# A graph layer with routed experts: whole scaled rows scattered to expert slots in DRAM, in place of a slot table and a gather

## The diff under test

A scattered row is now the scaled row itself (256 numbers) with the row's number, two weights and the first choice's expert mark behind it, 260 numbers in all. It is written once for each of the row's two slots. A tile is read from its slots in DRAM in four transfers of 32 partitions; the four numbers behind each row are read apart, on ScalarE's queue. The table of slots, its three loads, the gathers, the regrouping store and the separate store of scaled rows are gone. `norms` writes in place, one tile further down in the same buffer. Slots that no row fills in an expert's last tile are written by `pads`.

```diff
 # SyncE
-            def store(t, u, h):
-                sp.wait_ge(f_gat[u], 16 * h + 16)
...
-                sp.dma_start(by_row[u].rearrange("j p c -> p j c"), xs[:, u, :].rearrange("p (j c) -> p j c", j=4)
-                             ).then_inc(f_st[u], 16)
             def load(t, u, h):
-                sp.wait_ge(f_st[u], 16 * h + 16)
                 if not (isinstance(t, int) and t < 2):
-                    sp.sem_inc(s_held, 1)
                     sp.wait_ge(f_x, t - 1)
                     sp.sem_inc(s_held, 1)
-                sp.dma_start(xr[:, u, :], by_chunk[u]).then_inc(f_ld[u], 16)
+                col = sp.value_load(tc[0:1, ds(t, 1)], min_val=0, max_val=COLS - 1)
+                for j in range(4):
+                    sp.dma_start(xr[32 * j:32 * j + 32, u, :].rearrange("p (i c) -> p i c", i=4),
+                                 by_chunk[ds(col, 1), j, :, :, :].rearrange("t b i c -> (t b) i c")).then_inc(f_ld[u], 16)
...
+                if u == 13:
+                    sp.wait_ge(s_scat[0], 32 * RANGES[0][1])
+                    load(0, 0, 0)
+                    load(1, 1, 0)
                     fetch_w1(1, 1)
...
             def step_w(s, u, h):
                 fetch_w1(s + 2, u)
-                load(s + 3, 1 - u, h + 1 + u)
-                store(s + 4, u, h + 2)
+                load(s + 4, u, h + 2)
 # POOL
             def scatter(first, last):
...
                         pool.wait_ge(s_idx, r + 1)
-                        if r:
-                            pool.wait_ge(l_tab[r - 1], 16)
-                        else:
-                            pool.wait_ge(s_dummy, 16 * 5)
+                        pool.wait_ge(b_xf, RANGES[r][1])
                     nc.gpsimd.indirect_dma_start(out=slots[:, :], out_offset=bass.IndirectOffsetOnAxis(ap=slot_i[:, t, k:k + 1], axis=0),
-                                                 in_=pay[:, t, k, :], in_offset=None).then_inc(s_scat, 16)
+                                                 in_=x4[:, t, :], in_offset=None).then_inc(s_scat[r], 16)
+            def pads():
+                pool.wait_ge(s_pads, 1)
+                for e in range(NE):
+                    nc.gpsimd.indirect_dma_start(out=slots[:, :], out_offset=bass.IndirectOffsetOnAxis(ap=pad_i[:, e:e + 1], axis=0),
+                                                 in_=blank, in_offset=None).then_inc(s_scat[2], 16)
...
-            for j in range(2):
-                pool.wait_ge(b_outd[j], stored(21, j))
-            pool.wait_ge(b_xf, 21)
-            load_slots(0)
             inverse_spreads2(12)
-            for j in range(2):
-                pool.wait_ge(b_xfd[j], stored(RANGES[0][1], j))
...
+            inverse_spreads2(13)
+            scatter(done, done + 6)
+            done += 6
+            inverse_spreads2(14)
+            scatter(done, done + 6)
+            done += 6
...
-            FILL = {1: (13, 0), 3: (14, 8), 5: (14, 6)}
-            for t in range(6):
-                gather(t, t % 2, t // 2, 0)
...
+            for t in range(0, 34):
+                add(t, t % 2)
                 r = 1 if done < 2 * RANGES[1][1] else 2
-                more = min(2 * RANGES[r][1] - done, 2)
...
+                more = min(2 * RANGES[r][1] - done, 3)
+                scatter(done, done + more)
+                done += more
+                if t == 33:
+                    pads()
 # ScalarE
             def norms(u):
...
-                if u >= 2:
-                    act.wait_ge(b_xfd[u % 2], 16 * (u // 2))
+                act.wait_ge(b_outd[u % 2], 16 * (u // 2 + 1))
                 for t in range(a, b):
-                    nc.scalar.activation(xf[:, u % 2, t - a, :].rearrange("p (j h c) -> p h j c", j=4, h=NK),
+                    if t:
+                        act.wait_ge(b_xf, t)
+                    nc.scalar.activation(x4[:, t, 0:C].rearrange("p (j h c) -> p h j c", j=4, h=NK),
...
+            def behind(t, u):
+                if not (isinstance(t, int) and t < 2):
+                    act.wait_ge(f_yw, t - 1)
+                    act.sem_inc(s_held, 1)
+                col = act.value_load(tc[0:1, ds(t, 1)], min_val=0, max_val=COLS - 1)
+                act.dma_start(ex4[:, u, :], by_tile[ds(col, 1), :, C:SLOT].rearrange("t p c -> (t p) c")).then_inc(f_ex[u], 16)
+
             def step_f(t, u, last=False):
...
                 gelu(t, u, expert(t))
+                behind(t, u)
 # VectorE, at the end of place
-                link(nc.vector.reciprocal(pay[:, a:b, 0, 1], den[:, 0:n]))
-                nc.vector.tensor_tensor(pay[:, a:b, 1, 1], ex[:, 0:n], pay[:, a:b, 0, 1], ALU.mult).then_inc(s_idx, 1)
+                link(nc.vector.reciprocal(den[:, 0:n], den[:, 0:n]))
+                link(nc.vector.tensor_tensor(ex[:, 0:n], ex[:, 0:n], den[:, 0:n], ALU.mult))
+                dve.wait_ge(b_lg, len([v for v in range(NU) if UNITS[v][0] < b]))
+                link(nc.vector.tensor_copy(x4[:, a:b, C].bitcast(i32), ids[:, a:b]))
+                link(nc.vector.tensor_tensor(x4[:, a:b, C + 1], den[:, 0:n], ex[:, 0:n], ALU.subtract))
+                link(nc.vector.tensor_copy(x4[:, a:b, C + 2], ex[:, 0:n]))
+                nc.vector.tensor_copy(x4[:, a:b, C + 3], dd[:, 0, 0:n]).then_inc(s_idx, 1)
```

More of the change, by code:

```diff
@@ L35 @@
 COLS = NE * NT + 1
+SLOT = C + 4
 assert all(128 * k <= 2 * P * b - NE * (P - 1) + P - 1 for k, (_, b) in zip(LAT[1:3], RANGES))
@@ L49, in sb @@
             return ctx.enter_context(nc.sbuf_tensor(name, shape, dt))
-        X = sb("X", [P, NT * XE])
-        xe = X[:, :].rearrange("p (t c) -> p t c", c=XE)
+        X = sb("X", [P, (NT + 1) * XE])
+        xe = X[:, XE:(NT + 1) * XE].rearrange("p (t c) -> p t c", c=XE)
+        x4 = X[:, 0:NT * XE].rearrange("p (t c) -> p t c", c=XE)[:, :, 2:2 + SLOT]
         KX = sb("KX", [P, 2 * NT * C])
@@ L85, in gps_layer @@
         below, desc, br_sb = kall[:, 6024:6152], kall[:, 6152:6160], kall[:, 6160:6168]
-        pay = kall[:, 6168:6364].rearrange("p (t k c) -> p t k c", k=2, c=2)
+        ids = kall[:, 6168:6217].bitcast(i32)
+        pcol = kall[:, 6217:6218]
+        pad_e, pad_r, pad_b, pad_m, pad_d = (kall[:, a:a + NE] for a in (6224, 6240, 6248, 6256, 6272))
+        pad_n, pad_i = (kall[:, a:a + NE].bitcast(i32) for a in (6264, 6232))
         slot_i = kall[:, 6364:6462].bitcast(i32).rearrange("p (t k) -> p t k", k=2)
         valid, junk_at = kall[:, 6462:6463], kall[:, 6463:6464]
-        blank = kall[:, 6464:6464 + 2 * (COLS // 3)]
+        blank = kall[:, 6464:6464 + SLOT]
         ones = kall[:, 6726:6854]
@@ L112, in gps_layer @@
         mv, rsr, lnrs = sb("mv", [P, NT, 2]), sb("rsr", [P, NT, 2]), sb("lnrs", [P, NT])
[L113 removed]
+        var2, rs2, nb = mv[:, :, 0], kall[:, 8124:8222].rearrange("p (t k) -> p t k", k=2), mv[:, :, 1]
         edges_i = sb("edges_i", [P, NT * 2], i32)
[L115 to L116 removed]
+        bnst = kall[:, 2400:2424].rearrange("p (u c) -> p u c", u=4)
+        lg = HGS[:, :, :].rearrange("p u c -> p (u c)")[:, 736:896].rearrange("p (j c) -> p j c", j=8)
         wr_sb, wre = sb("wr_sb", [P, NK, NE]), sb("wre", [P, NK, LX])
@@ L133, in gps_layer @@
         xq = RING[:, 2304:2304 + 2 * C].rearrange("p (u c) -> p u c", u=2)
-        w1_tile = (GM[:, :, :].rearrange("p t c -> p (t c)")[:, 0:2048], X[:, 5400:5400 + NK * HID])
+        w1_tile = (GM[:, :, :].rearrange("p t c -> p (t c)")[:, 0:2048], X[:, 0:NK * HID])
         hidT = HGT[:, 0:4, :].rearrange("p g c -> p (g c)").rearrange("p (u c) -> p u c", u=2)
-        xat = [0]
+        xat = [3072]
         def xtake(n):
             xat[0] += n
-            return X[:, xat[0] - n:xat[0]]
+            return kall[:, xat[0] - n:xat[0]]
         NR = max(b - a for a, b in RANGES)
@@ L153, in gps_layer @@
         JM = max(LISTS)
-        ge, gd = (xtake(JM * NE)[0:1, :] for _ in range(2))
+        ge, gd = HGS[:, :, :].rearrange("p u c -> p (u c)")[0:1, NE * NT:NE * NT + JM * NE], RING[0:1, 0:JM * NE]
         ev, cv = (xtake(JM)[0:1, :] for _ in range(2))
[L156 to L162, removed]
+        assert xat[0] <= 5120
+        b2_all = kall[:, 0:NE * C]
         gm = GM[:, :, :].rearrange("p t c -> p (t c)")
         flng_sb, flnb_sb, b1_sb = gm[:, 2048:2064], gm[:, 2064:2080], gm[:, 2080:2144]
-        idx = gm[:, 2196:2200].bitcast(i32)
+        ex4 = gm[:, 2160:2168].rearrange("p (u c) -> p u c", u=2)
+        idx, wt = gm[:, 2196:2198].bitcast(i32), gm[:, 2168:2172].rearrange("p (u c) -> p u c", u=2)
         half = sb("half", [P, 1])
@@ L192, in gps_layer @@
             "b", "gate out sg og proj x2 var va va2 rs rr nb lg xf")
[L193 to L198, removed]
+        b_outd = sems("b", "outd0 outd1")
+        s_r, s_chosen, s_pos, s_posc, s_diff, s_exp, s_idx, s_list, s_dummy, s_mask, s_held, s_blank, s_pads = sems(
+            "s", "r chosen pos posc diff exp idx list dummy mask held blank pads")
+        s_scat, l_br = sems("s", "scat0 scat1 scat2"), sems("l", "br")[0]
```

(198 more changed lines are left out.)

41 lines of the change are left out of this document (14 added, 27 removed).

## The computation

```python
edge_index = jnp.stack([src, dst])
xn = _layernorm(x, axis=-1)                                  # x: 6250 x 256, fp32
x = x + gnn(xn, edge_index, ...) + mix(xn[None], ...)[0]     # graph part and linear attention
# the routed part, on the layer norm of the new x
xt = _layernorm(x)
logits = xt @ Wr + br                                        # 8 experts
probs = softmax(logits)
top_p, top_idx = jax.lax.top_k(probs, 2)
weights = top_p / top_p.sum(axis=-1, keepdims=True)
xn = (xt - mean(xt)) * rsqrt(var(xt) + 1e-5)
xe = xn[None] * ln_g[:, None, :] + ln_b[:, None, :]          # per expert
h = gelu(einsum('end,edh->enh', xe, W1) + b1)                # 256 -> 1024
y = einsum('enh,ehd->end', h, W2) + b2                       # 1024 -> 256
out = x + sum over the two chosen experts of weights * y
```

## Where the time went without the edit

| what | value |
|---|---|
| time, median of 3 runs | 1100.24 us (1098.5 to 1101.88) |
| time of the profiled execution | 1099.51 us |
| its span | 1097.7 us |
| TensorE (PE) busy | 1043.0 us, 95% of the span |
| VectorE, ScalarE, POOL busy | 366.7, 494.2, 576.1 us |
| DMA moved | 213.17 MB |
| 300 to 320 us: PE busy, granted clock | 19.19 of 20.00 us, 1.00 |
| 320 to 340 us: PE busy, granted clock | 5.64 of 20.00 us, 0.65 |
| 340 to 360 us: PE busy, granted clock | 15.59 of 20.00 us, 0.83 |
| 600 to 900 us: PE busy, granted clock, DMA share | 300.00 of 300.00 us, 1.00, 0.78 |

### Profiler output for the unedited kernel

The page is one execution under the profiler, slowest core; times in us unless marked ns, Lnnn a source line. Parts: engine busy times, 40 slices in busy tenths (PEclk is TensorE's granted clock), DMA queues, the critical chain, the costliest instruction groups (busy, mean ns, idle before and its releaser), DMA issues.

```text
span 1097.7 us, 25005 instructions
## 1 busy us (share of the span) xinstructions
PE 1043.0 (95%) x6224; PEld 908.8 (83%) x6225; DVE 366.7 (33%) x1158; ACT 494.2 (45%) x1423; POOL 576.1 (52%) x582
## 2 busy tenths in 40 slices
PE   7999989996984999999999999999999999999996
PEld 6667867553554999999999999999999999999995
DVE  5562577576752552121111111111111111111111
ACT  2656641244644655444444444444444444444441
POOL 2654868784746766776764444443343334444422
PEclk9999989898987999999999999999999999999998
DMA  9333112364486777778778877777777778777772
GB/s 288 110 88 101 52 51 74 122 200 154 166 293 187 230 224 201 235 229 237 225 224 237 235 229 223 224 223 224 221 221 219 224 229 229 225 223 223 224 210 33
DMA packets 150632, 213.17 MB, mean 194 GB/s; under 512 B 77120, under 2 KB 130368, under 8 KB 136000
## 3 DMA queue, kind: packets, MB, share of 16 engines
q1 hardware_dynamic: 121888, 176.26, 50.7%
q0 software_dynamic: 27456, 36.39, 15.0%
q10 hardware_dynamic: 1248, 0.08, 0.1%
HBM read 164.01 MB, written 48.66 MB: 194 GB/s over the span
## 4 chain that ended last, share of the span: by engine, by line
PE 77%; DMA 6%; POOL 6%; DVE 5%; issue 4%; ACT 2%; SPq 0%; DVEq 0%; POOLq 0%; ACTq 0%
PE bank L1456 32%; PE bank L1467 31%; PE bank L1244 7%; PE bank L1365 3%; POOL RING L479 3%; POOL RING L482 2%; DMA GM<-w_in 1%; PE bank L1239 1%; DMA regroup<-RING 1%; DMA RING<-x4p,GM 1%; DMA al_table<-KX 1%; DMA X<-slots 1%; DVE X L937 1%; ACT KX L701 1%; DMA rows_out<-X 0%
## 5 line engine op out<-in xcount | busy, mean ns | idle before, releaser
L760 ACT ACTIVATE HGT<-bank,GM 128x128 f32<-128x128 f32 x840 | 228.0, 382 | 365.7 <-PE bank L1456 361.5
L1467 PE MATMUL bank<-KX,HGT 128*128 x1680 | 379.9, 379 | 0.2 <-ACT HGT L760 0.2
L1467 PEld LDWEIGHTS bank<-KX,HGT 128*128 128x128 f32 x1680 | 311.5, 190 | 38.2 <-issue 0.4
L539 POOL DMA_INDIRECT rows_out<-RING,GM x105 | 167.8, 1598 | 269.5 <-DMA rows_out<-RING,GM 121.4
L1456 PEld LDWEIGHTS bank<-RING,GM 128*128 128x128 f32 x1696 | 198.8, 193 | 19.6 <-issue 17.1
L1456 PE MATMUL bank<-RING,GM 128*128 128x128 f32 x1696 | 199.8, 277 | 15.2 <-issue 14.0
L1456 PEld LDWEIGHTS bank<-RING,X 128*128 128x128 f32 x1664 | 193.8, 192 | 2.9 <-issue 0.3
L1456 PE MATMUL bank<-RING,X 128*128 128x128 f32 x1664 | 194.3, 275 | 0.0
L1187 DVE TENSOR_TENSOR RING<-bank,X 128x256 f32<-128x256 f32 x105 | 44.6, 425 | 365.8 <-issue 244.5
L527 POOL DMA_INDIRECT RING<-x4p,GM x105 | 105.2, 1002 | 87.8 <-POOL GM L524 72.9
L726 ACT ACTIVATE RING<-RING,GM 128x128 f32<-128x128 f32 x210 | 108.3, 639 | 24.4 <-DVE RING L1154 24.1
(11 more groups left out here) (236 smaller groups left out, 834.8 us busy)
## 6 DMA issues: line engine op xcount, KB each, us to landing
GM<-w_in SPq DMA_DIRECT2D x53, 1024.0 KB
X<-w_in SPq DMA_DIRECT2D x52, 1024.0 KB, 5.2
regroup<-RING SPq DMA_DIRECT2D x105, 128.0 KB
RING<-regroup SPq DMA_DIRECT2D x105, 128.0 KB
KX<-w_in SPq DMA_DIRECT2D x8, 1024.0 KB, 6.7
xt_table<-KX SPq DMA_DIRECT2D x7, 1036.0 KB, 4.8
X<-x_in SPq DMA_DIRECT2D x6, 896.0 KB, 11.0
rows_out<-X SPq DMA_DIRECT2D x7, 512.0 KB, 3.8
```

Source lines behind the costliest of these rows:

```text
L539: nc.gpsimd.indirect_dma_start(out=out, out_offset=bass.IndirectOffsetOnAxis(ap=idx[:, 2 + u:3 + u], axis=0), in_=yw[:, u, :], in_offset=N ...
L760: last = nc.scalar.activation(hidT[:, u, c * P:(c + 1) * P], bank[4 + 2 * u + c // HC][:, ds(c % HC * P, P)], ACT.Gelu, bias=b1_sb[:, ds(e ...
L1467: mm = nc.tensor.matmul(bank[1 + u][:, 0:C], hidT[:, u, c * P:(c + 1) * P], w2_all[:, ds(e * (2 * HC * C) + c * C, C)], start=(c == 0), st ...
```

## Forecast, written ahead of the run

POOL's order was taken to bound the passage into the expert stage, TensorE the pace after it. Tile 2 starting near 349 instead of 357.0 gains 8 us, scaling may cost a microsecond: 1092.5 us, 1085 to 1101.

## Measured

Change in run time: -0.77%.

| | before | after |
|---|---|---|
| time, median (lowest to highest) | 1100.01 us (1098.5 to 1101.88) | 1091.77 us (1090.33 to 1092.63) |
| ratio of the times, 95% interval | | 0.9923 (0.9904 to 0.9942) |
| time of the profiled execution, its span | 1099.51, 1097.7 us | 1092.63, 1090.8 us |
| TensorE, VectorE, ScalarE, POOL busy | 1043.0, 366.7, 494.2, 576.1 us | 1042.8, 399.2, 509.4, 451.8 us |
| DMA moved | 213.17 MB | 191.83 MB |

The changed kernel is 8.2 us faster. First its timeline through the passage from the second stage into the expert stage; the rows answer to the earlier trace rows: VectorE's scaling steps behind the last three powers (L977), the end of the placement (L1058), the first of the six scatters (L472), and TensorE's first product of tile 0, second product of tile 0 and first product of tile 2.

The account below looks back on a forecast made before the run.

Parts of the forecast that it names:

- the one cause that the forecast counted: Passage into the expert stage: POOL's program order holds VectorE back, with waits of 5.62 and 8.60 us.
- The step that failed: Passage into the expert stage: of 14.2 us of VectorE's waiting some 11 go; tile 2 starts 8 us earlier.
- The second placement: Ahead of the expert stage: the last placement, which ended at 341.9, ends near 331.
- Six scatters ahead of the last power: POOL, second range: they wait for the placement and take 8 us, the power 1.5, so about 340.5.
- A scatter of whole rows: On POOL: costs no more than a small one, 979 ns and a gap of 0.36 us each.
- the forecast's way to a slower kernel: POOL ahead of the last power: 1598 ns per scatter, 17 us over 28 scatters, 1109 us; chance of slower 0.11.
- Tile 0's second product: TensorE, entering the expert stage: starts about 5 us behind the last power, takes 3.7; tile 2 starts near 349.
- Nothing was to be gained in the expert stage and at the end: Expert stage: TensorE busy all 300 us from 600 to 900, so lighter queues save nothing; the end stays.

## Afterwards

### Why the prediction came true in its time, and only half in its reasons

The kernel was forecast at 1092.5 us and measured at 1091.77, where the kernel before took 1100.01. The time was met partly by luck: the one cause that the forecast counted would have gained nothing alone, and the change took away a second one, which the forecast did not count, in the same step.

- **The main cause.** The passage into the expert stage became 7.1 us shorter (43.2 to 36.2 us from a mark in the last but two unit to the start of tile 2), and that needed both parts of the change. With POOL's powers moved ahead alone, in the old kernel, the time was 1.0026 of before (1.0011 to 1.0041) and the passage 45.5 us. With the short way of the data alone (rows read straight from their slots), POOL held on the same events as before, it was 0.9957 (0.9940 to 0.9973) and the passage 42.0. With both, on the same chip as the held kernel, it was 0.9900 (0.9879 to 0.9922) and the passage 36.1. Taking away that hold on POOL is worth 6.3 us, but only once SyncE no longer waits for gathers and regrouping stores.
- **The step that failed.** The prediction put the whole gain down to POOL's order: drop POOL's table load and gathers, 11 of VectorE's 14.2 us of waiting go, and after what six scatters give back, tile 2 starts 8 us earlier. With the old way of the data that is not so. With the order alone changed those waits fell to 3.5 us, yet TensorE waited 5.10 us ahead of tile 2 for weights that SyncE asked for late, since it waited 9.0 us for a regrouping store. The prediction priced gather, store and reload only in the steady expert stage, where they cost nothing, and left them out of the passage, where they ended together with POOL's powers. The profile had it: SyncE's waits for the regrouping store were 12.5 us in one group, and TensorE's last wait ahead of tile 2, though of only 0.70 us, was for the weights.
- **The second placement (experts and slots for the second range of tiles) was to end near 331.** It ended at 330.8.
- **Six scatters ahead of the last power were to give 8 us back.** VectorE waited 8.39 us there, and the power was done at 339.8, forecast at 340.5. With that power raised ahead of the scatters, the passage is 3.4 us shorter in the profile, so not all of the 8 us lies on the path: TensorE then waits 1.66 us for the next tile's rows.
- **A scatter of whole rows was to cost POOL no more than a small one.** It took 978 ns against 979; so the forecast's way to a slower kernel, 1598 ns for each scatter, did not come about.
- **Tile 0's second product was to take 3.7 us and tile 2 to start near 349.** These terms were too small: the product began 6.2 us after the last power (339.8 to 346.0), which was estimated at 5, and it took 5.40 us, after TensorE had waited 4.5 us for the GELU, with a granted clock of 0.83 from 340 to 350 us. Tile 2 started at 351.27.
- **Nothing was to be gained in the expert stage and at the end.** From tile 2's start to the end of the span it was 740.7 us before and 739.5 after, about 1 us less, though the DMA share fell from 0.78 to 0.69: TensorE was busy for 300.00 of 300 us in both.

One thing stays open. With the short way alone the kernel is 4.7 us faster than before, while in its two profiles the passage is only 0.2 and 1.3 us shorter (43.0 and 42.0 against 43.2) and the part behind it 0.9. The rest would lie ahead of the mark, but the mark itself lies between 312.0 and 316.7 us in the profiled executions, too wide for a single profile to tell. And the short way was tried alone only by such waits on like events, not with the old table load and gathers themselves on POOL, which could not stay once the data no longer goes through them; since those events come earlier on the short way, the hold made VectorE wait 7.5 us ahead of the placement, not 14.2. The 6.3 us are the price of this hold.

### What to carry to other kernels

Where a stage starts, follow every engine's program that feeds it, the DMA-issuing one too: an idle row names the release that came last for that engine, not the one that would have held it next. Before a wait is priced at its full length, ask what the engine would have met behind it; here taking away 10.7 of 14.2 us of VectorE's waiting was worth nothing while SyncE's waits for the old way of the data stayed (12.5 us for regrouping stores in the kernel before). And a transfer moved back in a shared queue comes to stand ahead of something else: with the bias load behind the store, the store landed 5.2 us after its issue in place of 9.9, but tile 2 started 8.2 us after its weights were asked for in place of 5.8.

### What the runs showed of the hardware

- A 128 KB store from SyncE's queue landed 2.8 us after its issue with little ahead of it, 5.2 us behind two stores of 384 and 512 KB, and 8.8 and 9.9 us behind these two and a 1 MB load. The Trainium skill (DMA: Bandwidth & Descriptors, "Queues, rings and completion order") says that SyncE's transfers share one row of rings and that each DMA engine consumes a ring's descriptors in order. The four stores agree with it, and so do the landings in the kernel before: the load, the two stores and the small store behind them landed in the order of their issue, at 346.1, 347.5, 349.1 and 349.6.
- An indirect scatter of 128 rows of 1040 bytes held POOL 978 ns, one of 128 rows of 8 bytes 979 ns.
- Tile 0's first product, after TensorE had stood idle for 9.0 to 18.1 us, took between 5.30 and 6.51 us, against 3.73 for tile 2's in the changed kernel; the length does not follow the idle time in step (5.50 after 9.04 us, 5.30 after 14.04, 6.14 after 13.75, 6.51 after 18.10). With only POOL's order changed, the granted clock read 0.50 from 330 to 340 us, the 1.2 GHz level, while TensorE did nothing. So in these runs an idle stretch cost more than its own length: in that kernel 2.8 us more in two products.
